# Two attentions whose exponentials are taken by ScalarE straight from PSUM

### What is the reference?

```python
Q, K, V = split_heads(q @ W_q.T), split_heads(k @ W_k.T), split_heads(v @ W_v.T)
scores = einsum('bhqd,bhkd->bhqk', Q, K) / sqrt(16)
scores = where(mask == 0, -inf, scores)      # second attention only
out = einsum('bhqk,bhkd->bhqd', softmax(scores, -1), V)
x = x + concat(out) @ W_o.T
```

### Which lines change?

The block mask that builds the keys now carries the factor -1/4 (minus one over the root of 16), so the scores in PSUM are scaled and negated; the mask's bias changes its sign. VectorE takes a minimum instead of a maximum, and no longer subtracts. ScalarE takes the exponential of each head (77 columns) from PSUM, with scale -1 and the minimum as bias: 16 instructions for a tile instead of two. The PSUM bank comes free by the exponentials of a group, not by its subtraction.

```diff
@@ TensorE, scores
-                    pe.wait_ge(sub_ready, j * QU + k - 1)
+                    pe.wait_ge(p_ready, j * QU + k - 1)
@@ TensorE, transposed_weights
-                    pe.wait_ge(p_ready, i * 2 + k // 2 + 1)
+                    pe.wait_ge(p_ready, i * QU + k + 2)
@@ ScalarE, exps
-                    act.wait_ge(sub_ready, j * QU + 2 * e + 2)
-                    act.activation(pr[:, p, e, 0:UW], pr[:, p, e, 0:UW], ACT.Exp,
-                                   scale=float(DK) ** -0.5).then_inc(p_ready, 1)
+                    for k in range(2 * e, 2 * e + 2):
+                        act.wait_ge(max_ready, j * QU + k + 1)
+                        for h in range(GRP):
+                            at = ((k % 2) * GRP + h) * SK
+                            last = act.activation(pr[:, p, e, at:at + SK], ps_s[:, k % 2, h * SK:(h + 1) * SK], ACT.Exp,
+                                                  scale=-1.0, bias=mx[:, p, k, h:h + 1])
+                        last.then_inc(p_ready, 1)
@@ VectorE, bias
-                    dve.tensor_scalar(mb[:, p, :], mi[:, p, :], 0.0, -3e38, ALU.is_equal, ALU.mult).then_inc(mask_ready, 1)
+                    dve.tensor_scalar(mb[:, p, :], mi[:, p, :], 0.0, 3e38, ALU.is_equal, ALU.mult).then_inc(mask_ready, 1)
@@ VectorE, less_max
-                to = pr[:, p, k // 2, (k % 2) * GRP * SK:(k % 2 + 1) * GRP * SK].rearrange("p (h k) -> p h k", h=GRP)
-                dve.tensor_reduce(mx[:, p, k], s, AX.X, ALU.max).then_inc(max_ready, 1)
-                dve.wait_ge(max_ready, j * QU + k + 1)
-                dve.tensor_tensor(to, s, mx[:, p, k].unsqueeze(2).broadcast_to([P, GRP, SK]),
-                                  ALU.subtract).then_inc(sub_ready, 1)
+                dve.tensor_reduce(mx[:, p, k], s, AX.X, ALU.min).then_inc(max_ready, 1)
@@ constants
-        "bmask": np.repeat(np.eye(HU, dtype=np.float32), DK, axis=0),
+        "bmask": -np.float32(DK) ** -0.5 * np.repeat(np.eye(HU, dtype=np.float32), DK, axis=0),
```

More of the change, by code:

```diff
@@ L185, in attention @@
             "y_ready", "yo_ready", "yo_copied", "q_ready", "q_copied"))
-        s_ready, max_ready, sub_ready, p_ready, pT_ready, pT_copied = (sem(n) for n in (
-            "s_ready", "max_ready", "sub_ready", "p_ready", "pT_ready", "pT_copied"))
+        s_ready, max_ready, p_ready, pT_ready, pT_copied = (sem(n) for n in (
+            "s_ready", "max_ready", "p_ready", "pT_ready", "pT_copied"))
         av_ready, sum_inv, o_ready, out_ready, res_done, stats = (sem(n) for n in (
```

### What did one profiled run look like?

How to read it: one execution, slowest core, us unless ns; L and a number is a source line. 1 busy time by engine, 2 the same in 40 slices (tenths; PEclk the granted TensorE clock), 3 DMA queues, 4 the chain that set the end, 5 groups by cost and what they waited for, 6 DMA issues and landing times. The chain is left out here.

```text
span 1886.9 us, 47701 instructions
## 1 busy us (share of the span) xinstructions
PE 1719.3 (91%) x17932; PEld 1439.3 (76%) x17932; DVE 1405.2 (74%) x5039; ACT 528.1 (28%) x916; POOL 137.7 (7%) x182
## 2 busy tenths in 40 slices
PE   3999995789999999999999999999877999997586
PEld 2888885568888888888888888888765888887554
DVE  5677775958888888888888888887936878885333
ACT  1444442421132123212311221132002444443121
POOL 2000000000000000000000000000002111100624
PEclk7999996889999999999999999999888999997588
DMA  8111113830000000000000000000012122210231
GB/s 277 59 50 50 50 42 127 68 30 2 18 19 9 12 19 19 3 18 19 20 2 19 19 19 3 18 14 11 4 34 64 54 91 83 81 52 18 75 109 56
DMA packets 66574, 81.90 MB, mean 43 GB/s; under 512 B 16059, under 2 KB 57989, under 8 KB 65878
## 3 DMA queue, kind: packets, MB, share of 16 engines
q1 hardware_dynamic: 54518, 58.27, 11.9%
q0 software_dynamic: 7712, 16.88, 3.0%
q10 hardware_dynamic: 4160, 4.19, 0.7%
HBM read 59.05 MB, written 25.30 MB: 45 GB/s over the span
## 5 line engine op out<-in xcount | busy, mean ns | idle before, releaser
L842 PE MATMUL pe_ps_o<-pe_up,pb_hid 128*128 128x256 f32 x2048 | 449.9, 381 | 1.4 <-DVE pb_hid L1084 1.4
L842 PEld LDWEIGHTS pe_ps_o<-pe_up,pb_hid 128*128 128x128 f32 x2048 | 388.1, 191 | 53.5 <-DVE pb_hid L1084 1.6
L924 ACT ACTIVATE pb_hid<-pe_ps_h,pe_back 128x512 f32<-128x512 f32 x256 | 175.8, 687 | 435.7 <-PE pe_ps_h L819 435.7
L819 PE MATMUL pe_ps_h<-pe_x_hi,pe_down_hi 128*128 128x256 f16 x1024 | 282.5, 276 | 4.3 <-issue 3.3
L819 PE MATMUL pe_ps_h<-pe_x_hi,pe_down_lo 128*128 128x256 f16 x1024 | 281.1, 274 | 4.9 <-issue 4.9
L819 PE MATMUL pe_ps_h<-pe_x_lo,pe_down_hi 128*128 128x256 f16 x1024 | 281.2, 275 | 0.0
L1084 DVE TENSOR_TENSOR pb_hid<-pb_hid,pe_ps_w 128x512 f32<-128x512 f32 x256 | 164.4, 683 | 113.5 <-PE pe_ps_w L832 113.0
L362 PEld LDWEIGHTS a_ps_v<-a_vals_bd,a_pT 128*128 128x128 f32 x1280 | 184.8, 190 | 30.7 <-issue 2.1
L362 PE MATMUL a_ps_v<-a_vals_bd,a_pT 128*128 (+1 forms) x1280 | 190.1, 279 | 0.2
L832 PEld LDWEIGHTS pe_ps_w<-pe_cols,pe_rows 64*128 64x128 f16 x8192 | 132.7, 97 | 74.9 <-issue 74.5
L338 PE MATMUL a_ps_s<-a_keys_bd,a_qT 128*128 (+1 forms) x512 | 176.7, 427 | 2.7 <-DVE a_pr L549 2.3
(11 more groups left out here) (209 smaller groups left out, 2328.0 us busy)
## 6 DMA issues: line engine op xcount, KB each, us to landing
slots_d<-in_blank SPq DMA_DIRECT2D x1, 4160.0 KB, 66.3
re_taken<-slots_d SPq DMA_DIRECT2D x8, 520.0 KB, 7.3
a_x_all<-in_x ACTq DMA_DIRECT2D x4, 1024.0 KB, 14.7
a_xr<-in_x SPq DMA_DIRECT2D x32, 128.0 KB, 2.1
a_xa<-in_x POOLq DMA_DIRECT2D x32, 128.0 KB, 2.3
pb_hid<-in_down SPq DMA_DIRECT2D x1, 4096.0 KB, 18.3
x<-a_xo SPq DMA_DIRECT2D x32, 128.0 KB, 1.7
pe_x<-x SPq DMA_DIRECT2D x16, 256.0 KB, 2.9
```

The source lines that it names most:

```text
L819: last = pe.matmul(ps_h[:, g % 2, j, :], w_part[:, c, f, :], x_part[:, p, c, :], start=(c == 0 and n == 0), stop=(c == DC - 1 and n == 2))
L842: last = pe.matmul(ps_o[:, q, :], hid[:, p, f, q * P:(q + 1) * P], up[:, f, :], start=(f == 0), stop=(f == NF - 1))
L924: act.activation(hid[:, p, 2 * g:2 * g + 2, :], ps_h[:, g % 2], ACT.Gelu, scale=back[:, 0:1]).then_inc(hid_ready, 1)
```

### How fast was the old version?

| | |
|---|---|
| time, median of 3 | 1882.79 us (1882.63 to 1883.7) |
| time of the profiled execution | 1888.77 us, span 1886.9 us |
| busy over the span: TensorE, its weight load, VectorE, ScalarE | 91%, 76%, 74%, 28% |
| attention 0, 200 to 278 us: TensorE, VectorE, ScalarE busy | 78.00, 56.41, 34.63 us |
| attention 1, 1450 to 1550 us: TensorE, VectorE, ScalarE busy | 100.00, 79.82, 43.56 us |
| maximum (L547), subtraction (L549) | 256 each, 475 and 478 ns |
| exponential (L438), 128 x 616 | 128, 717 ns |

### What did the forecast say?

The prediction took TensorE to be the limit in both attentions. From 1882.8 us, 17 us lost in attention 1 and 8 us gained at o gave about 1892 us, range 1880 to 1906.

### Faster or slower?

New time over old: 1.0068, so slower.

The changed kernel took 1897.06 us (median of 4, 1893.15 to 1898.36) beside 1883.24 us (1882.63 to 1885.5) before: ratio 1.0068, interval 1.005 to 1.0085. Timed once more later, beside runs of the kernel before at that time, it took 1893.43 us and the ratio was 1.0041 (1.0026 to 1.0056). So it is slower, by 0.4 to 0.7% in the two timings.

What follows compares the result with a forecast made beforehand.

Steps and rivals of the forecast that it cites:

- VectorE hides behind TensorE: Both attentions: VectorE's share of each tile is hidden, so removing four 0.48 us subtractions gains only where TensorE waits for VectorE.
- TensorE's only steady wait for VectorE: Before the weight load for transposing normalised output o: 0.17 us per tile, at most 10.5 us over 62 tiles, say 8.
- A small exponential takes 0.32 us: ScalarE, 77 elements from PSUM with a bias: 0.32 us each, four 0.92, some 3.7 us per tile for 1.4 before.
- In attention 0 the small exponentials fit: Attention 0: the third group of exponentials lies well ahead of the scores that need its PSUM bank, so it still fits.
- In attention 1 the mask's load: Attention 1: next tile's first scores wait for the third group, behind the qT copy; 0.45 to 0.9 us, 17 in all.
- Sum: Whole kernel: 1882.8 us plus 17 lost in attention 1 minus 8 gained at o, about 1892 us.
- The forecast's way to a gain: Small exponentials follow every 0.12 us, attention 1's delay shrinks to 0.15 us (5 in all), o's whole gain stays: 1878 us.

### Why was the prediction right?

The main cause of the outcome: in attention 1 the PSUM bank of a group of scores came free by ScalarE instead of VectorE, and ScalarE's program had the copy of `qT` ahead of the third group's exponentials. TensorE, whose matmuls ran without a gap there before, now waited in every tile: the weight load of the mask stood idle for 0.42 us, until ScalarE was done. With nothing changed but the four exponentials of that group put ahead of the copy, attention 1 took 274.9 us for 291.0, and the kernel 1878.57 us, faster than the kernel before (ratio 0.9961).

- *VectorE hides behind TensorE, so four subtractions less per tile gain little.* Right. VectorE's busy time fell by 113 us, and with the order of ScalarE mended the two attentions together gained only 10.3 us.
- *TensorE's only steady wait for VectorE, 0.17 us per tile before o, vanishes: 8 us, at most 10.5.* Right in kind, slightly under-sized. Attention 0 went from 258.0 to 252.7 us, and attention 1, with the order mended, from 279.9 to 274.9: that is 5.3 and 5.0 us, nearly all that was forecast as possible.
- *A small exponential takes 0.32 us, four of them 0.92, a tile's sixteen some 3.7 us.* They took 0.338 us, 0.97 us, and 238.3 us over 64 tiles, 3.72 us each.
- *In attention 0 the small exponentials fit, as the third group lies well ahead of the scores that need its bank.* Right: attention 0 got faster, and with the change there alone the kernel took 1881.24 us (0.9976). But the prediction looked only at the third group. The fourth seems to be the tight one: with small exponentials from SBUF, each group of four behind a subtraction of 0.48 us on VectorE, attention 0 took 9.5 us longer than in the kernel before, and its trace has ScalarE's copies late behind the fourth group. No run tests this by itself.
- *In attention 1 the mask's load, the first of the next tile's scores, is 0.45 to 0.9 us late, likeliest 0.55, in all 17 us.* Right. (From the end times that the prediction gives for the four exponentials, the delay is 0.50 to 0.85 us.) The load came 1.72 us behind the transposition of the queries instead of 1.22, 0.50 us later; a tile took 0.58 us more than with the order mended, and the attention 16.1 us more.
- *Sum: 17 us lost and 8 gained on 1882.8 us give 1892, so 9 more.* The lengths of the two attentions give 11.1 - 5.3 = 5.8 us more. The two timings gave 13.8 and 7.4 us more, at 1897.06 and 1893.43 us, both within the range. The terms stand as forecast, with the gain about 2 us larger. What the first timing has beyond 5.8 us lies in neither attention of the traces and is no work of these terms; it is no more than the spread of the executions of one kernel (1879.9 to 1889.5 us before). The forecast's way to a gain, 5 us lost and all 10.5 gained, adds up to 1877 us, not to the 1878 named.

### What carries over to other kernels?

When work moves to an engine that is mostly idle, look at the place in that engine's order where it lands, and at what it now releases: a buffer's release moves with its last reader. A wait of TensorE is found by following that release through what stands ahead of it on the new engine; here a reorder of four instructions turned a loss of 0.4 to 0.7% into a gain of 0.4%. An engine that is busy 35% of the span can still hold up the kernel, if its work may start only late and something urgent stands behind it.

### What did the runs show of the hardware?

Small exponentials follow each other faster from PSUM than from SBUF. From SBUF one took 346 ns and eight in a row 2.11 us, the next after (2.11 - 0.346) / 7 = 0.252 us; from PSUM one took 338 ns and four in a row 0.97 us, the next after (0.97 - 0.338) / 3 = 0.211 us. The Trainium skill, "Perfetto Trace Analysis", section "Optimizing Scalar/DVE Operations", gives a data-access overhead of about 93 ns for ScalarE on SBUF and about 51 on PSUM; the 41 ns between the two spacings are near the 42 between these figures. The same section says that "breaking up instructions may allow work to be completed sooner" where ScalarE or VectorE isn't saturated but causes bubbles on other engines. Here ScalarE caused next to none in the kernel before (TensorE was busy for all of 1450 to 1550 us), and cutting alone brought nothing: with one exponential from SBUF cut into eight, all behind one wait, the kernel took 1960.93 us, and 1898.3 with each half behind its own wait, against 1884.65 and 1886.05 us for the kernel before timed beside them, where it is uncut.
